# Adding the pixel branch's input to its projection: an identity product on TensorE, or an addition by DVE in PSUM

## The edit

The identity weights `proj_p` and their product go. DVE adds the bias and the branch's input to the lower half of the mix's bank, in place, before ACT reads it. ACT's rounding and DVE's rest no longer add the bias. In each step DVE's new token `a` stands after the 21st `u`, ACT's `y` one exponential later (after the 22nd `e`), and a mix's bank is left out of the plan for 7 uses in place of 6.

```diff
-ACT_STEP1 = "e k e e e e e e e e e e e e e e e e e e e e y e e e e e e e e e r e e"
-DVE_STEP1 = "u u k u u u u u u u u n0 u c u u n1 u n2 u n3 u u u u u u u u u z u y u u f u u u u u"
+ACT_STEP1 = "e k e e e e e e e e e e e e e e e e e e e e e y e e e e e e e e r e e"
+DVE_STEP1 = "u u k u u u u u u u u n0 u c u u n1 u n2 u n3 u u u u u u a u u u z u y u u f u u u u u"
...
-DVE_LAST1 = "k q1 n0 n1 n2 q3 n3 y q5 q7"
-HELD = {'mix': 6, 'sum': 8, 'attn': 2, 'row': 5}
+DVE_LAST1 = "k q1 n0 n1 n2 q3 n3 a q5 y q7"
+HELD = {'mix': 7, 'sum': 8, 'attn': 2, 'row': 5}
...
                     pe.wait_ge(u_ready, step_no(b, 1, c - 1) + 1 + 1)
-                    mm(mix_bank(c)[0:C, :], proj_p[:, :], pc[:, chunk(c - 1)], stop=False)
-                    last = mm(mix_bank(c)[0:C, :], proj_v[:, :], normed[:, :], start=False)
+                    last = mm(mix_bank(c)[0:C, :], proj_v[:, :], normed[:, :])
...
                 if c > 0:
-                    last = affine(image_rows(y_pad, 0, c - 1), rows(mix_bank(c)[0:C, :]), bias=bv_g[:, :])
+
+                    act.wait_ge(mix_added, b * NCH + c)
+                    last = affine(image_rows(y_pad, 0, c - 1), rows(mix_bank(c)[0:C, :]))
...
+            def add_residual(b, c):
+
+
+                dve.wait_ge(mix_ready, mix_no(b, c) + 1)
+                sums = mix_bank(c)[0:C, :]
+                v.scalar_tensor_tensor(out=sums, in0=sums, scalar=bv_g[:, :], in1=pc[0:C, chunk(c - 1)],
+                                       op0=ALU.add, op1=ALU.add).then_inc(mix_added, 1)
...
                 if c > 0 and 0 in parts:
-                    last = v.scalar_tensor_tensor(out=image_rows(y_pad, 1, c - 1), in0=rows(mix_bank(c)[0:C, :]),
-                                                  scalar=bv_g[:, :], in1=image_rows(y_pad, 0, c - 1).bitcast(F32),
-                                                  op0=ALU.add, op1=ALU.subtract)
+                    last = v.tensor_tensor(image_rows(y_pad, 1, c - 1), rows(mix_bank(c)[0:C, :]),
+                                           image_rows(y_pad, 0, c - 1).bitcast(F32), ALU.subtract)
...
+                    elif kind == "a" and before:
+                        add_residual(b, c)
...
                 elif c == 1:
+                    add_residual(b, NCH)
                     split_mix(b, NCH)
```

More of the change, by code:

```diff
@@ L126 @@
              "r x x w")
-ACT_STEP1 = "e k e e e e e e e e e e e e e e e e e e e e y e e e e e e e e e r e e"
-DVE_STEP1 = "u u k u u u u u u u u n0 u c u u n1 u n2 u n3 u u u u u u u u u z u y u u f u u u u u"
+ACT_STEP1 = "e k e e e e e e e e e e e e e e e e e e e e e y e e e e e e e e r e e"
+DVE_STEP1 = "u u k u u u u u u u u n0 u c u u n1 u n2 u n3 u u u u u u a u u u z u y u u f u u u u u"
 PE_LAST1 = ("P1 x x p x x x w x w x x w x S x w A x x w x T x w x x w x x w x x w x m x w x x w x x w x x w x x w "
              "x x w")
-ACT_LAST1 = "e k e e e e e e e e e e e e e e e e e e e e y e e e e e e e e e e e"
-DVE_LAST1 = "k q1 n0 n1 n2 q3 n3 y q5 q7"
-HELD = {'mix': 6, 'sum': 8, 'attn': 2, 'row': 5}
+ACT_LAST1 = "e k e e e e e e e e e e e e e e e e e e e e e y e e e e e e e e e e"
+DVE_LAST1 = "k q1 n0 n1 n2 q3 n3 a q5 y q7"
+HELD = {'mix': 7, 'sum': 8, 'attn': 2, 'row': 5}
 def plan_ring1():
@@ L198 @@
 X_PARTS = 4
-PROJ_LOADS = 9
+PROJ_LOADS = 8
 SETUP_STEPS = 11
@@ L223, in build @@
         proj_y = sb("proj_y", [P, C])
-        proj_p = sb("proj_p", [P, C])
         proj_v = sb("proj_v", [P, C])
@@ L339, in build @@
         mix_ready = sem("mix_ready")
+        mix_added = sem("mix_added")
         mix_coarse = sem("mix_coarse")
@@ L499, in _ @@
             loads = ((idn[:], ident), (proj_y[0:C, :], ident[0:C, 0:C]), (proj_y[C:96, :], w_o0),
-                     (proj_p[0:C, :], ident[0:C, 0:C]), (proj_v[0:C, :], w_v), (proj_v[C:P, :], w_v), (wqk[0:C, :], w_qk), (wout[:], w_out),
+                     (proj_v[0:C, :], w_v), (proj_v[C:P, :], w_v), (wqk[0:C, :], w_qk), (wout[:], w_out),
                      (fold_sums[:], fold))
@@ L1436, in _ @@
             for t in (qs[:, :, :].bitcast(F32), mx_cols[:, :, :, :].bitcast(F32), mx_cols1[:, :, :, :], wqk[C:P, :],
-                      proj_y[96:P, :], proj_p[C:P, :], cam_w[0:C, :]):
+                      proj_y[96:P, :], cam_w[0:C, :]):
                 v.memset(t, 0.0)
```

## The program it belongs to

```python
def pam(x, wq, bq, wk, bk, wv, bv, gamma):          # position attention ("pixel branch")
    xf = x.reshape(N, Cc, L)                         # Cc = 64, L = 4096
    q, k = wq @ xf + bq, wk @ xf + bk
    attn = softmax(q^T k)                            # 4096 x 4096
    v = wv @ xf + bv
    return gamma * (v @ attn^T) + x

def cam(x, gamma): ...                               # channel attention, 64 x 64, also gamma * out + x

p = bn_relu(conv3x3(x, w_pam1)); p = pam(p); p = bn_relu(conv3x3(p, w_pam2))
c = bn_relu(conv3x3(x, w_cam1)); c = cam(c); c = bn_relu(conv3x3(c, w_cam2))
out = w_out @ (p + c) + b_out
```

## Where the time went without the edit

| | |
|---|---|
| time, median of 3 | 904.69 us (904.64 to 905.09) |
| the profiled execution: its time | 904.65 us |
| its span on the slowest core | 902.9 us (cores: 900.4 to 902.9) |
| PE busy | 847.9 us, 94% |
| DVE busy | 641.6 us, 71% |
| ACT busy | 538.4 us, 60% |
| POOL busy | 527.6 us, 58% |
| granted PE clock, the 8 cores | 0.970 to 0.976 |
| chain of waits that ended last | PE 78%, DVE 14%, ACT 4%, issue 3%, POOL 1% |

### One profiled run, no edit

The page is one execution under the profiler, slowest core; times in us unless marked ns, Lnnn a source line. Parts: engine busy times, 40 slices in busy tenths (PEclk is TensorE's granted clock), DMA queues, the critical chain, the costliest instruction groups (busy, mean ns, idle before and its releaser), DMA issues.

```text
span 902.9 us, 15617 instructions; the slowest of 8 cores (900.4 to 902.9 us)
## 1 busy us (share of the span) xinstructions
PE 847.9 (94%) x6132; PEld 386.8 (43%) x6132; DVE 641.6 (71%) x1175; ACT 538.4 (60%) x896; POOL 527.6 (58%) x321
## 2 busy tenths in 40 slices
PE   5899999899999999999989999999999999999997
PEld 2444465443333333334644435654333333333364
DVE  8688456887888788745677865578787878784442
ACT  6377633466676667675646774335676667667632
POOL 7422333289888888863311233335988888888400
PEclk9699999899999999999999999997999999999998
DMA  4000000000000000000000000000000000000001
GB/s 111 0 1 1 1 24 0 1 1 2 1 1 2 13 1 1 2 1 12 23 14 12 1 1 1 1 1 1 1 2 1 1 1 1 1 2 1 1 12 36
DMA packets 3529, 6.65 MB, mean 7 GB/s; under 512 B 1280, under 2 KB 1536, under 8 KB 3456
## 3 DMA queue, kind: packets, MB, share of 16 engines
q1 hardware_dynamic: 3232, 5.61, 2.6%
q10 hardware_dynamic: 224, 0.04, 0.0%
HBM read 3.56 MB, written 2.10 MB: 6 GB/s over the span
## 4 chain that ended last, share of the span: by engine, by line
PE 78%; DVE 14%; ACT 4%; issue 3%; POOL 1%; DMA 0%; ACTq 0%; DVEq 0%
PE work L658 29%; PE acc L658 29%; PE ring L658 19%; DVE mx L1488 6%; ACT probs L1246 2%; DVE mx L1544 1%; DVE mx_cols L1504 1%; DVE y_pad L1606 1%; DVE c_pad L1610 1%; DVE keys L1749 1%; PE acc L993 1%; DMA wi<-in_w_in 0%; DVE pooled L1523 0%; ACT coarse L1160 0%; ACT pc L1324 0%
## 5 line engine op out<-in xcount | busy, mean ns | idle before, releaser
L1246 ACT ACTIVATE probs<-work 128x512 f32<-128x512 f32 x512 | 281.1, 597 | 110.2 <-PE work L658 105.9
L658 PE MATMUL acc<-probs,pt_ct 64*64 64x512 f32 x2048 | 288.4, 602 | 6.4 <-ACT probs L1246 5.9
L1488 DVE TENSOR_REDUCE mx<-ring 128x1 f32<-128x512 f32 x320 | 211.4, 681 | 76.1 <-PE ring L658 75.5
L607 POOL TENSOR_TENSOR duos<-probs 128x1024 f32<-128x1024 f32 x90 | 211.8, 2354 | 69.0 <-ACT probs L1246 52.8
L658 PE MATMUL work<-x_in,keys 64*64 64x512 bf16 x1024 | 166.9, 386 | 13.1 <-ACT probs L1246 11.7
L1488 DVE TENSOR_REDUCE mx<-work 128x1 f32<-128x512 f32 x192 | 130.4, 679 | 25.6 <-PE work L658 25.3
L658 PE MATMUL ring<-keys,x_in 64*64 64x512 bf16 (+1 forms) x576 | 116.3, 399 | 3.3 <-DVE keys L1797 1.1
L658 PEld LDWEIGHTS work<-x_in,keys 64*64 64x64 bf16 x1024 | 58.4, 107 | 112.4 <-issue 57.3
L658 PEld LDWEIGHTS acc<-probs,pt_ct 64*64 64x64 f32 x2048 | 81.3, 133 | 41.9 <-ACT probs L1246 29.0
L1544 DVE TENSOR_REDUCE mx<-ring 128x1 f32<-128x512 f32 x116 | 76.2, 687 | 17.8 <-PE ring L658 17.0
L658 PE MATMUL work<-y_pad,w 128*128 128x512 f32 x288 | 85.6, 432 | 2.2 <-DVE y_pad L1597 2.2
(11 more groups left out here) (173 smaller groups left out, 1105.5 us busy)
## 6 DMA issues: line engine op xcount, KB each, us to landing
x_in<-in_x SPq DMA_DIRECT2D x8, 256.0 KB, 4.0
out<-quads SPq DMA_DIRECT2D x16, 128.0 KB, 2.4
pc<-in_w_c SPq DMA_DIRECT2D x1, 576.0 KB, 5.2
pc<-in_w_c2p SPq DMA_DIRECT2D x1, 288.0 KB, 5.5
pc<-in_w_c2c SPq DMA_DIRECT2D x1, 288.0 KB, 6.5
idn<-in_ident SPq DMA_DIRECT2D x1, 64.0 KB, 5.6
wi<-in_w_in ACTq DMA_DIRECT2D x1, 32.0 KB, 4.0
proj_v<-in_w_v SPq DMA_DIRECT2D x2, 16.0 KB, 3.8
```

The source lines that it names most:

```text
L607: nc.gpsimd.tensor_tensor(duos[:, :, :], *halves, ALU.add).then_inc(duo_ready, 1)
L658: return nc.tensor.matmul(o, a, r, start=start, stop=stop)
L1246: nc.scalar.activation(probs[:, t % 8, :], score_bank(c, t), ACT.Exp).then_inc(exp_done, 1)
L1488: v.tensor_reduce(mx[:, par, lt, kc:kc + 1], bank, AX.X, ALU.max).then_inc(max_done, 1)
```

## A guess before measuring

TensorE was taken to set the second attention's pace (busy 25.63 of 27 us), DVE close behind. 16 mixes at 0.55 to 0.86 us give 9 to 14 us, likeliest 10.7: 894.0 us, range 889.5 to 901.0.

## Measured

The edit saved 0.95% of the run time.

The changed kernel takes 896.34 us against 904.89 us before (medians of 4 runs each), a ratio of 0.9905 with a 95% interval of 0.9891 to 0.9919: 8.55 us, or 0.95%, faster. The profiled execution took 896.53 us; its slowest core spans 894.7 us (the cores 892.6 to 894.7), 8.2 us less than before. Three runs of this document stood far above the others because one die ran at a lower granted clock (0.81 to 0.92): one of the changed kernel (986.83 us), one of it with 6 uses (985.55) and one of the kernel before when it was timed again (948.86); they count in the medians given, and the ratios leave them out. Core 6 is shown in both traces.

What follows compares the result with a forecast made beforehand.

Steps and rivals of the forecast that it cites:

- The product's size: Second attention's mix: dropping the identity product takes about 0.86 us of TensorE from each of 16 mixes, at most 13.8 us.
- The hole: Behind the mix, DVE idles 1.50 us waiting for TensorE; its 0.75 us addition mostly fits, so its busy stretch begins 0.6 to 0.86 us earlier.
- The other side: DVE's back-to-back stretch limits, addition does not fit: 14 steps pay up to 0.6 us each, about 912 us; slower by over 0.2%: 0.07.
- The new round trip: In the mix, ScalarE's copies follow DVE's addition; ScalarE takes an exponential ahead of them, so it should not starve.
- 16 x 0.55 to 0.86 us: Sum over the 16 mixes with pixel work: 9 to 14 us gained, 10.7 us taken as likeliest.
- the ring's bank: A mix's bank, held one use longer, makes some gain come back as waits; not sized apart from waits for ScalarE.
- The last mix of each image: It has no channel product beside the value product, but was claimed to lose the same 0.86 us.

## Looking back

### Why the prediction was right, and where its sum was off

The main cause of the measured outcome is the product that left TensorE: with it left out of the old kernel and nothing in its place, the kernel took 891.45 us against 904.83, 13.4 us less by the medians and 12.8 by the ratio. The change got only 8.55 us, mainly because it also told the plan of the PSUM ring to leave a mix's bank out for 7 uses in place of 6; with 6 put back, the changed kernel took 891.24 us, 5.1 us less than with 7. The prediction of 894.0 us was 2.3 us too low.

- The product's size. It was read as 0.86 us of 1.86 us that a mix holds the chain, for 16 mixes, at most 13.8 us. This held: the mix holds the chain for 1.01 us after the change, and without the product and without an addition a steady step of the old kernel fell from 30.23 to 29.37 us. The reading behind it was rougher than its result: it took the end of the mix as near 223.9 us, where the row of the chain ends at 224.13.
- The hole. DVE's addition was expected to take 0.75 us and to fit the 1.50 us in which DVE waited for TensorE behind the mix, so that the next maximum comes about 0.55 us earlier and the one after it 0.6 to 0.86 us. Measured from where the mix begins on the chain, the addition took 0.75 us, the first maximum came 0.56 us earlier (2.28 us behind the mix before, 1.72 after) and the second 0.86 us (3.36 and 2.50). With the addition cut to one column the steady step stayed at 29.79 us, and the kernel took 895.74 us against 896.34; and the changed kernel with 6 uses, addition and all, was no slower than the kernel without product and addition (891.24 and 891.45).
- The other side, about 912 us if the addition does not fit the hole and delays DVE's back-to-back stretch, did not come (14 steps of 0.6 us would be 913.1). The stretch is indeed on the chain, but it begins 0.86 us earlier, as the addition lies ahead of it.
- The new round trip (DVE adds, then ACT copies) was not expected to starve ScalarE, and in the steps it did not: ACT takes its exponential at 283.90 and its first copy at 284.42 without a wait for DVE's addition, which is over at 284.32.
- The step that was mis-sized is the term "16 x 0.55 to 0.86 us", with about 3 us taken off for waits on ScalarE and the ring's bank, for 10.7 us in all. Ten of the 16 mixes (steps 1 to 5 of both images) brought 0.43 us each, and step 0 of each image, which has no pixel product and was not in the sum, lost 0.28 us. The reason is one reduction of DVE: with 7 uses the next unit gets the bank that DVE reads one reduction later, and PE stood idle for 0.73 us until it was over. Of these 0.73 us a step loses 0.49 (29.80 us against 29.31 with 6 uses), since without the wait DVE holds the chain up to the row of maxima anyway. On the old kernel, the 7 alone made the steady step 0.47 us longer and the whole 908.77 us. The prediction named this bank, but its share stood unsized in the 3 us; behind which reduction the bank comes free could have been read from the plan and the order of DVE's tokens.
- The last mix of each image, its ninth, was counted like the others. In image 1 it brought the whole 0.86 us: the changed kernel was 6.43 us ahead of the old one at the last normalised chunk and 7.28 us behind the mix. In image 0 it brought nothing. The timeline of the changed kernel behind it:

```profile
425.93 0.75 DVE L1607 SCALAR_TENSOR_TENSOR ring<-ring,bv_g,pc 64x512 f32<-64x512 f32 x1
...
426.77 0.60 ACT L1159 ACTIVATE y_pad<-ring 64x512 fp32r<-64x512 f32 x1 [1.70 <-DVE ring L1607]
...
427.40 0.69 DVE L1615 TENSOR_TENSOR y_pad<-ring,y_pad 64x512 fp32r<-64x512 f32 x1 [0.72 <-ACT y_pad L1159]
...
428.12 0.69 DVE L1752 TENSOR_REDUCE pooled<-acc 64x128 f32<-64x512 f32 x1
...
429.80 0.81 ACT L1385 ACTIVATE probs<-probs,bn 128x512 f32<-128x512 f32 x1
...
430.75 1.08 PE L658 MATMUL ring<-probs,wout 128*64 128x512 f32 x4 [0.93 <-ACT probs L1385]
```

There the addition, ACT's copy and DVE's rest stand in a row, DVE's pooling for the next image waits behind it in DVE's order, and PE, which made its product 0.86 us sooner, waited 0.93 us for ACT. With the addition cut to one column PE waited 0.41 us at this place. In the old kernel without product and addition it did not wait, and came to this product 0.87 us sooner behind the last normalised chunk than before; so the addition's place in the order, and in part its length, takes back what the product gives. Image 1 has no next image to pool for, and no such wait.

The balance of core 6 closes: the second attention of image 0 began 0.37 us later; image 0 then changed by 0.28 (step 0) - 5 x 0.43 (steps 1 to 5) - 0.91 (step 6, whose mix's bank the plan gives to no further unit) - 0.69 (step 7, up to the last `normed`) = -3.47 us and image 1 by -3.42; 0.10 us were given back between the images; 0.86 us came from the last mix; and 0.84 us from TensorE's clock in the final product. That is 0.37 - 3.47 - 3.42 + 0.10 - 0.86 - 0.84 = -8.12 us, against 8.2 us of span. The 0.84 us of the clock are luck and no part of the forecast's reasons.

Two pages bear on this. The Trainium skill, page "TensorEngine Tiling (Array Packing)", section "PSUM Bottleneck", says that packing the array makes TensorE faster but not the emptying of PSUM, which may then become the bottleneck. The runs here agree only in part: PE did come to wait 0.73 us for a bank that DVE had yet to read, but with 6 uses that wait was gone and the whole gain arrived, so it was the order in which banks came free, and not DVE's speed at emptying them. And the Trainium skill, page "VectorE: DVE Perf Modes", section "The TRN2 errata", gives 691 ns as measured for a 4-byte tensor_tensor addition of 512 elements. The rest in that form, a subtraction with one operand in PSUM, took 685 to 687 ns here; the form with a scalar beside the tensors took 745 to 752 ns.

### What to carry to other kernels

A product with an identity that only adds costs TensorE its full length (0.86 us for 512 columns of 4-byte floats here), and where TensorE sets the pace and another engine has a hole right behind it, the addition there is nearly free. Where buffers are given out by a plan, look after each change of a hold or an order at which instruction the next user is released: one position further in DVE's order was worth 5.1 us here, more than half of what the change gained. And price each term of the sum at every place where it stands: an operation that hides in a loop can stand in the open at a loop's end, as the addition does in the ninth mix of the first image.

### What the runs showed of the hardware

TensorE's clock moved 0.84 us of core 6's span. Before its final product TensorE is idle for 2.29 us in both kernels; the granted clock in that idle time is still 1.00, the upper level. In the product itself (second row of each group; the window's columns are as above, the clock third from the end) it was 0.53 on core 6 before, so almost wholly at the lower level of 1.2 GHz, and 0.95 after:

```profile
894.40:896.70 2.30, 0.03 (x1) 0.02 (x1) 0.69 (x1) 1.39 (x2) 0.00 (x0) 1.00 0.00 0
896.70:898.70 2.00, 1.92 (x4) 0.25 (x4) 0.03 (x1) 0.00 (x0) 0.00 (x0) 0.53 0.00 0
```

```profile
887.10:889.40 2.30, 0.04 (x1) 0.00 (x0) 0.69 (x1) 1.39 (x2) 0.00 (x0) 1.00 0.01 4
889.40:890.50 1.10, 1.07 (x4) 0.23 (x4) 0.00 (x0) 0.00 (x0) 0.00 (x0) 0.95 0.00 0
```

The product took 1.92 us before and 1.08 after. It is not fixed by the kernel: before, core 0 had 1.08 us, cores 1, 3 and 4 had 1.53 to 1.65, and cores 2, 5, 6 and 7 had 1.92 to 1.98; after, core 0 had 1.97 us and the others 1.08 to 1.10. What decides it on a core no run shows. With a difference of 8.55 us between the kernels it changes little, but it is as large as one of the terms of the sum.
